# Query, key and value projections as products of rounded parts, and an expert stage of 135 turns

## What was changed

The inputs and weights of the query, key and value projections are split: y and the weights are rounded to float32r, the rests y_low and w_low are written by VectorE, and each float32 product becomes three (high with high, high with low, low with high). The four tiles y, y_low, w_high and w_low lie where the expert gate weights are loaded, and these are now loaded later, together with the up weights. The stages of some jobs and the order of jobs on every engine are new. The expert stage has 135 turns, 7 ahead of the loop; TensorE's loop body there holds 64 turns and not 16.

```diff
@@ sizes
-NBLK = -(-BLOCKS // XBUF) * XBUF
+NBLK = BLOCKS
+FIRST_BLOCKS = NBLK % XBUF or XBUF
 STAGE_NAMES = [
     "ld_x y",
-    "st_k st_q k q sk1 sq1 sk2 sq2 a_k a_q ck0 cq0 ck1 cq1 g_k g_q",
-    "ld_k0 ld_q ld_k1 v ms0 ms1 ms2 ms3 ms4 ms5 ms6 ms7 ms8 ms9 ms10 ms11 ms12 ms13 ms14 vlin rm0 rm1 rm2 rm3 "
-    "rm4 rm5 rm6 rm7 rm8 rm9 rm10 rm11 rm12 g_v",
-    "ld_mx ms15 mt st0 st1 st2 st3 pv0 st4 pv1 st5 st6 st7 pv2 rm13 rm14 rm15 mxs mxr exp0 exp1 exp2 exp3 ov0 "
-    "ov1 exp4 exp5 exp6 exp7",
-    "ld_res pv3 tr0 tr1 aro wo i f norm0 norm1 resid ov2 ov3 a_at g_o",
-    "h x1 gsum gsum1 info cum hm hs a_i a_f ln a_x1 dec gates",
-    "st_x1 hid lg hf lgc top a_hid",
-    "rank ranks places aex",
+    "st_k st_q k q yl sk1 sk2 sq1 sq2 a_k a_q ck0 ck1 cq0 cq1 g_k g_q",
+    "ld_k0 ld_q ld_k1 v ms0 ms1 ms2 ms3 ms4 ms5 ms6 ms7 ms8 ms9 ms10 vlin rm0 rm1 rm2 rm3 rm4 rm5 rm6 rm7 rm8 "
+    "rm9 rm10",
+    "ld_mx ms11 ms12 ms13 ms14 ms15 mt st0 st1 st2 st3 pv0 st4 st5 pv1 rm11 rm12 rm13 rm14 rm15 mxs mxr exp0 "
+    "exp1 exp2 ov0 exp3 exp4 g_v",
+    "ld_res st6 st7 pv2 pv3 tr0 tr1 aro wo norm0 norm1 resid exp5 ov1 exp6 ov2 exp7 ov3 a_at g_o",
+    "st_x1 i f h x1 gsum gsum1 info cum a_i a_f ln a_x1",
+    "lg hid hm hs hf lgc dec a_hid gates",
+    "rank top ranks places aex",
     "scat"]
 STAGES = {name: stage for stage, names in enumerate(STAGE_NAMES) for name in names.split()}
 DEPTH = max(STAGES.values())
@@ -80,8 +81,8 @@
 DRAIN = NB - 1 + 4
-JOBS = ["k", "q", "v", "pv3", "mt", "tr0", "tr1", "rank", "h", "hid", None, "pv0", "pv1", "aro", "lg", "x1",
-        "wo", "pv2", "i", "f"]
+JOBS = ["pv2", "i", "f", "k", "v", "mt", "pv3", "q", "tr0", "tr1", "h", "rank", None, "pv0", "x1", "lg",
+        "aro", "hid", "wo", "pv1"]
 class Batch:
+        with ExitStack() as inputs:
+            def sb_inputs(name, shape):
+                return inputs.enter_context(nc.sbuf_tensor(name, shape, F32R))
+            y, y_low = sb_inputs("y", [P, 2, 2, NT]), sb_inputs("y_low", [P, 2, 2, NT])
+            w_high_all, w_low_all = sb_inputs("w_high", [P, 6, D]), sb_inputs("w_low", [P, 6, D])
+        w_high, w_low = ([x[:, 2 * n:2 * n + 2] for n in range(3)] for x in (w_high_all, w_low_all))
...
-        wq, wk, wv = early([2, D]), early([2, D]), early([2, D])
+        w_in = early([6, D])
-        y = early([2, 2, NT])
...
-                    if a.has(1):
-                        sp.wait_ge(v_y.sem, v_y.of(a.back(1)))
+                        sp.wait_ge(v_yl.sem, v_yl.of(a.back(1)))
...
-                if s.i is None and 4 <= s.offset < 4 + PARTS:
-                    load_experts(gate_mem, w_gate, s.offset - 4, gate_w_in)
                 if s.i is None and s.offset == UP_STEP:
                     sp.wait_ge(pe["v"].sem, pe["v"].of(Batch(None, NB - 1)))
                     sp.wait_ge(q_stored.sems[Batch(None, NB - 1).par], q_stored.of(Batch(None, NB - 1)))
                     sp.wait_ge(k_stored.sems[Batch(None, NB - 1).par], k_stored.of(Batch(None, NB - 1)))
+                    for n in range(PARTS):
+                        load_experts(gate_mem, w_gate, n, gate_w_in)
...
+            act.wait_ge(consts_in, CONSTS)
+            act.copy(w_high_all[:], w_in[:]).then_inc(qkv_high, 1)
...
+            v.wait_ge(qkv_high, 1)
+            tt(w_low_all[:], w_in[:], w_high_all[:].bitcast(F32), ALU.subtract).then_inc(qkv_low, 1)
...
+            def inputs_rest(y_):
+                if y_.there:
+                    v.wait_ge(v_y.sem, v_y.of(y_))
+                    for k in range(2):
+                        last = v.scalar_tensor_tensor(out=y_low[:, y_.par, k], in0=x_in[:, k], scalar=g1[:, k, bass.ds(y_.index, 1)],
+                                                      in1=y[:, y_.par, k].bitcast(F32), op0=ALU.mult, op1=ALU.subtract)
+                    last.then_inc(v_yl.sem, 1)
...
                 n = s.batch
+                inputs_rest(n("yl"))
+                row_max(n("rm11"), 11)
...
+            def project_inputs(s, name, n):
+                b = s.batch(name)
+                if b.there:
+                    if not b.has(1):
+                        pe_.wait_ge(qkv_low, 1)
+                    pe_.wait_ge(v_yl.sem, v_yl.of(b))
+                    for free, value in bank_free(s, name):
+                        pe_.wait_ge(free, value)
+                    products = ((w_high[n], y), (w_high[n], y_low), (w_low[n], y))
+                    for c in range(2):
+                        for k in range(2):
+                            for at, (w, x) in enumerate(products):
+                                last = pe_.matmul(bank[name][:, c * NT:c * NT + NT], w[:, k, c * P:c * P + P], x[:, b.par, k],
+                                                  start=(k == 0 and at == 0), stop=(k == 1 and at == 2))
+                    last.then_inc(pe[name].sem, 1)
...
-                    pe_.wait_ge(v_y.sem, v_y.of(m))
+                    pe_.wait_ge(v_yl.sem, v_yl.of(m))
                     for free, value in bank_free(s, "v"):
                         pe_.wait_ge(free, value)
                     for c in range(2):
                         for k in range(2):
-                            last = pe_.matmul(bank["v"][:, c * D:c * D + D], y[:, m.par, k, c * P:c * P + P], wv[:, k],
-                                              start=(k == 0), stop=(k == 1))
+                            for at, (w, x) in enumerate(((w_high[2], y), (w_low[2], y), (w_high[2], y_low))):
+                                last = pe_.matmul(bank["v"][:, c * D:c * D + D], x[:, m.par, k, c * P:c * P + P], w[:, k],
+                                                  start=(k == 0 and at == 0), stop=(k == 1 and at == 2))
                     last.then_inc(pe["v"].sem, 1)
...
             def step(s):
-                x1_of, y_of = (lambda z: x1[:, z.par]), (lambda z: y[:, z.par])
-                max_scores(s, 15)
-                project(s, "k", wk, y_of, v_y)
-                project(s, "q", wq, y_of, v_y)
-                values(s)
-                max_scores(s, 0)
-                outputs(s, 3)
-                turn_maxima(s)
-                max_scores(s, 1)
-                max_scores(s, 2)
-                turn_outputs(s, 0)
-                max_scores(s, 3)
-                turn_outputs(s, 1)
-                max_scores(s, 4)
-                max_scores(s, 5)
-                scores(s, 0)
-                ranks(s)
-                scores(s, 1)
-                project(s, "h", wh, x1_of, v_x1)
-                max_scores(s, 6)
-                turn(s, "hid", lambda z: hid, v_hid)
-                scores(s, 2)
-                max_scores(s, 7)
-                scores(s, 3)
-                max_scores(s, 8)
-                outputs(s, 0)
-                scores(s, 4)
-                max_scores(s, 9)
-                outputs(s, 1)
-                turn(s, "aro", lambda z: o_rope, g_o)
-                scores(s, 5)
-                logits(s)
-                max_scores(s, 10)
-                turn(s, "x1", x1_of, v_x1)
+                x1_of = lambda z: x1[:, z.par]
+                scores(s, 6)
                 max_scores(s, 11)
-                project(s, "wo", wo, lambda z: o_T, a_at)
-                scores(s, 6)
+                scores(s, 7)
                 max_scores(s, 12)
-                scores(s, 7)
                 outputs(s, 2)
                 project(s, "i", wi, x1_of, v_x1)
                 max_scores(s, 13)
                 max_scores(s, 14)
                 project(s, "f", wf, x1_of, v_x1)
+                max_scores(s, 15)
+                project_inputs(s, "k", 1)
+                values(s)
+                turn_maxima(s)
+                max_scores(s, 0)
+                max_scores(s, 1)
+                outputs(s, 3)
+                project_inputs(s, "q", 0)
+                max_scores(s, 2)
+                max_scores(s, 3)
+                scores(s, 0)
+                turn_outputs(s, 0)
+                scores(s, 1)
+                max_scores(s, 4)
+                turn_outputs(s, 1)
+                project(s, "h", wh, x1_of, v_x1)
+                ranks(s)
+                max_scores(s, 5)
+                max_scores(s, 6)
+                scores(s, 2)
+                scores(s, 3)
+                outputs(s, 0)
+                turn(s, "x1", x1_of, v_x1)
+                max_scores(s, 7)
+                max_scores(s, 8)
+                logits(s)
+                turn(s, "aro", lambda z: o_rope, g_o)
+                scores(s, 4)
+                turn(s, "hid", lambda z: hid, v_hid)
+                project(s, "wo", wo, lambda z: o_T, a_at)
+                scores(s, 5)
+                max_scores(s, 9)
+                max_scores(s, 10)
+                outputs(s, 1)
...
-            per_loop = 2 * XBUF
-            for k in range(XBUF):
-                ffn(*(Batch(None, k - n, NBLK, XBUF) for n in range(3)), k == XBUF - 1)
-            with pe_.Fori(0, (NBLK - XBUF) // per_loop) as i:
+            per_loop = 8 * XBUF
```

(108 more changed lines are left out.)

## What the kernel has to compute

```python
x = x + attn(cond(x, cond_1024))          # q, k, v = y @ Wq.T + bq, ...
#   q, k, v = apply_rope(...); probs = softmax(q k.T / 4); out = apply_rope(probs @ v, -rope) @ Wo.T + bo
h = cond2(x)                              # forget, input and candidate projections, two running sums
out = x + ffn(h)
#   top 2 of 8 experts for each token: silu(h @ gate_w[e]) * (h @ up_w[e]) @ down_w[e], weighted
```

## The kernel as it stood

| | before |
|---|---|
| median of 3 runs | 1709.04 us |
| profiled execution, its own time | 1707.11 us |
| its span in the trace | 1705.1 us |
| TensorE (PE) busy | 1579.2 us, 93% |
| VectorE (DVE) busy | 1334.9 us, 78% |
| ScalarE (ACT) busy | 1125.9 us, 66% |
| GpSimd (POOL) busy | 907.1 us, 53% |
| mean granted TensorE clock | 0.975 |

### Its profile

One profiled execution on the slowest core, in us unless ns is written; L12 is line 12 of the kernel. 1 busy time (PEld: TensorE's weight loads), 2 busy tenths in 40 slices (PEclk: granted clock), 3 DMA queues, 4 the chain that ended last, 5 costly groups with the idle time before them and its releaser, 6 DMA issues.

```text
span 1705.1 us, 38764 instructions
## 1 busy us (share of the span) xinstructions
PE 1579.2 (93%) x10530; PEld 1241.0 (73%) x10531; DVE 1334.9 (78%) x2888; ACT 1125.9 (66%) x1948; POOL 907.1 (53%) x807
## 2 busy tenths in 40 slices
PE   3899999999999999999999848999999999999997
PEld 3467777777777777767676637888888888888886
DVE  3677898989898989898998677777677767767775
ACT  2467787878787878787787854555555555555554
POOL 3465778677777777777776441333333333333333
PEclk8799999999999999999999969999999999999999
DMA  5556545464545464546455252333333333333332
GB/s 167 118 124 162 148 125 140 123 139 113 143 113 142 110 152 109 151 103 148 113 140 182 92 183 50 56 57 54 57 55 53 57 57 55 53 57 57 54 54 34
DMA packets 144485, 174.83 MB, mean 103 GB/s; under 512 B 18096, under 2 KB 128944, under 8 KB 139440
## 3 DMA queue, kind: packets, MB, share of 16 engines
q1 hardware_dynamic: 118128, 137.94, 31.0%
q0 software_dynamic: 25728, 35.67, 12.7%
q10 hardware_dynamic: 576, 0.56, 0.1%
HBM read 102.98 MB, written 70.59 MB: 102 GB/s over the span
## 4 chain that ended last, share of the span: by engine, by line
PE 71%; DVE 13%; issue 6%; DMA 4%; SPq 2%; ACT 1%; POOL 1%; DVEq 0%; POOLq 0%; ACTq 0%
PE ps_job L1478 14%; PE ps_st L1712 11%; PE ps_st L1737 11%; PE ps_job L1749 7%; PE ps_job L1506 5%; DVE mx L1068 4%; PE ps_sm L1543 4%; PE ps_job L1753 4%; PE ps_sm L1728 3%; DMA scores_mem<-q_parts 3%; PE ps_st L1524 3%; PE ps_job L1565 3%; DVE mid_mem L1038 2%; PE ps_sm L1721 2%; PE ps_job L1491 2%
## 5 line engine op out<-in xcount | busy, mean ns | idle before, releaser
L757 POOL DMA_INDIRECT out_rows<-ysb,xb x136 | 211.6, 1556 | 472.1 <-DVE ysb L1421 418.6
L1068 DVE TENSOR_REDUCE mx<-ps_sm 128x2 f32<-128x512 f32 x512 | 337.8, 682 | 19.5 <-PE ps_sm L1543 17.9
L1007 ACT CAST wd_parts<-wd_all 128x1024 fp32r x136 | 142.5, 1048 | 289.5 <-PE ps_job L1753 289.5
L1038 DVE TENSOR_TENSOR wd_parts<-wd_all,wd_parts 128x1024 fp32r<-128x1024 f32 x136 | 166.7, 1226 | 183.6 <-ACT wd_parts L1007 183.3
L797 ACT ACTIVATE att_mem<-ps_st 128x1024 f32<-128x1024 f32 x256 | 249.4, 1033 | 5.7 <-PE ps_st L1524 5.2
L1543 PE MATMUL ps_sm<-scores_mem 96*128 96x256 bf16 x1024 | 191.9, 280 | 42.1 <-DVE mx L1068 27.2
L1737 PE MATMUL ps_st<-wu_high,xb_T 128*128 x544 | 204.4, 417 | 3.4 <-DVE wu_low L1038 3.4
L1712 PE MATMUL ps_st<-wg_high,xb_T 128*128 x544 | 194.2, 397 | 6.3 <-issue 5.0
L718 POOL DMA_INDIRECT sorted_rows<-hrow,slots x128 | 137.1, 1071 | 86.0 <-issue 46.0
L1478 PE MATMUL ps_job<-mid_mem 128*128 128x256 f32 x752 | 180.8, 383 | 0.0
L1543 PEld LDWEIGHTS ps_sm<-scores_mem 96*128 96x128 bf16 x1024 | 87.9, 101 | 102.3 <-DVE mx L1068 60.2
(11 more groups left out here) (211 smaller groups left out, 3609.4 us busy)
## 6 DMA issues: line engine op xcount, KB each, us to landing
scores_mem<-k_parts SPq DMA_DIRECT2D x384, 64.0 KB, 5.5
xb<-sorted_rows SPq DMA_DIRECT2D x136, 136.0 KB, 2.1
k_parts<-stage_mem SPq DMA_DIRECT2D x32, 384.0 KB, 2.7
q_parts<-stage_mem SPq DMA_DIRECT2D x32, 384.0 KB, 3.0
scores_mem<-q_parts SPq DMA_DIRECT2D x32, 384.0 KB, 4.5
stage_mem<-in_xT SPq DMA_DIRECT2D x32, 256.0 KB, 2.7
scores_mem<-q_parts SPq DMA_DIRECT2D x32, 256.0 KB, 5.4
mid_mem<-in_xT SPq DMA_DIRECT2D x32, 256.0 KB, 5.3
```

The lines of the kernel that those rows point to most:

```text
L757: pool.indirect_dma_start(out=out, out_offset=bass.IndirectOffsetOnAxis(ap=xb[:, n.par, ROW_ID:ROW_ID + 1].bitcast(U32), axis=0), in_=ysb[ ...
L1007: act.copy(wd_parts[:, :, 0], wd_all[:, bass.ds(column, 2 * FF)].rearrange("p (k d) -> p k d", k=4)).then_inc(f_wh.sem, 1)
L1038: return v.tensor_tensor(o, a, b, op)
L1068: v.tensor_reduce(mx[:, :, h], ps_sm[h % 2][:], AX.X, ALU.max).then_inc(v_max.sem, 1)
```

## A guess before measuring

TensorE paces the steps before, VectorE would be fuller after, and TensorE bounds the expert stage. 1709 - 22 (steps) - 6 (one turn) - 3 (loop ends) + 2 (drain) = 1680 us, range 1661 to 1700.

## On the chip

New time over old: 1.0366, so slower.

The kernel after takes 1772.75 us (median of 4 runs, 1770.28 to 1774.40) against 1709.04 us: 1.0366 times the time of before, 95% interval 1.0348 to 1.0383. It is slower by 64 us. The profiled execution took 1772.02 us, with a span of 1770.2 us.

A forecast was written before the change was run, and what follows sets the result against it.

The forecast's parts named there:

- TensorE's load falls by 1.0 us a step: Steps before the expert stage: 36 rounded products, 4.2 us, replace twelve float32 ones, 5.2 us; TensorE's load becomes 26.6 us.
- VectorE's load rises to 27.0 us a step and is then the fuller engine: Steps: writing y_low adds two VectorE operations of 480 ns, 0.96 us, to its load of 26.0 us.
- With the new orders the step stands 1.1 us above VectorE's load, 28.1 us: Steps: the step shortens from 28.8 to 28.1 us, 0.7 us over about 31 steps, 22 us gained.
- the slack of before: Steps of the kernel before: the step stood 1.2 us above TensorE's load.
- The way to slower: Steps: VectorE's added operations and the projections' wait for y_low stretch the step by 0.6 us, 1721 us; slower: 0.06.
- The drain takes 2 us more: Drain after the steps: it gets more work and the gate weights arrive later, costing 2 us.
- The expert stage gives 9 us: TensorE-bound expert stage: one turn fewer, 6 us, and six of eight loop ends dropped, 3 us.

The follow-up runs named there:

- the six variants: The kernel after with: orders of before; float32 products; gap filled; one GpSimd operation less; attention output's turn three or two jobs later on TensorE. 1705.12 to 1870.13 us.
- Four short gaps: The kernel after with the turn of the attention output two jobs later on TensorE, some VectorE and ScalarE jobs moved to match: 1745.01 us, 1.0209 of before.

## Review

### Why the prediction was wrong

**The cause.** The kernel became 64 us slower because the new orders close a chain that is longer than any engine's work: query product on TensorE, copy on ScalarE, rotation of the query and then of the attention output on GpSimd, turn of that output on TensorE. It takes 10.6 us from the end of the query product, and TensorE's order had 8.8 us of other work for that time. So TensorE stands idle for 1.8 us in each step, and 1.4 us behind that gap begin nearly four microseconds in which the granted clock is 0.57. The step grew from 28.9 to 30.7 us. With the stages and orders of before and everything else of the change kept, the kernel took 1705.12 us and not 1772.75. With one 1.7 us operation of GpSimd's left out of the chain it took 1711.84 us. With the gap filled by 15 unread products the low clock went and the kernel took 1740.69 us. The Trainium skill, TensorE: Matmul & The Clock Gate, section "HAM oscillation — how this bites in real kernels", describes a kernel whose array falls back to the lower clock at a wait that returns in every pass, so that the cost is paid each time. The trace agrees in kind: the output projection's median record is 634 ns in the kernel after, with the gap in each step, and 379 ns before the change.

**TensorE's load falls by 1.0 us a step.** Right in direction, too large: key and value products run at 0.126 us each, the query's twelve in 1.5 us, so 4.6 us in place of 5.2, a fall of 0.6 us.

**VectorE's load rises to 27.0 us a step and is then the fuller engine.** Right where the orders of before were kept: 187.6 of 200 us in a step of 28.9 is 27.1 us. It binds harder than I said: with those orders the step only fell by 0.1 us by its first and last turn of the maxima, and the kernel by 4.4 us, for TensorE's wait for maxima grew from 12.1 to 19.1 us in 400 us.

**With the new orders the step stands 1.1 us above VectorE's load, 28.1 us.** This is the step of the prediction that failed, and it carried 22 us of the forecast gain. The step became 30.7 us. I took the step as the fullest engine's load plus the slack of before, although every engine's order was rewritten. The order decides which chains run from one engine to another and back, and such a chain can be longer than every load: in the kernel after each engine was less busy than before. The diff showed the query product moved behind the values, the turn of the maxima, two maxima and an attention product; between it and the turn of the attention output TensorE has 8.8 us of work, where before it was 14.7 us from one to the other. The durations of GpSimd's eight operations on the query and the attention output were in the trace of before, 8.4 us in all. They would have shown that a gap comes and only half of its size, 0.9 us by estimate: in the kernel after the same eight took 9.3 us. In the orders of before, gaps of that length left the clock at 1.00. Nor is it the query alone. GpSimd rotates the key first and waited 0.5 us for the query behind it, so with the query product moved forward again, and nothing else, an estimated 1.3 us of the gap would be left. That was not tried.

**The way to slower.** I had it at 1721 us, through VectorE and the wait of the projections for y_low, with a chance of 6%. That way was not the one: no product waited for y_low between 400 and 800 us, and in the new orders with float32 products and no y_low at all the kernel took 1791.77 us, 19 us more than with the rounded ones.

**The clock.** It was in no term. The output projection takes 3.5 us at the low clock, from its first start to the next job's, and 1.7 us at the full one, which over 31 steps is an estimated 54 us. Filling the gap gave back 32 us of them; waits for VectorE's maxima, 0.4 us a step, came up in its place.

**The drain takes 2 us more.** It took 12.9 us more, and 9.5 us of that is one wait. SyncE issues the gate and up weights (8.4 MB) at 988.2 us and the last maxima, two transfers of 8 KB, at 1002.6. These land behind the weights, 10.3 us after their issue. TensorE waits 10.9 us for them, where before the longest such wait was 1.4 us. With the orders of before and the same later load the wait was 2.8 us and the drain 79.4 us against 77.0: there the maxima were issued 22 us after the weights and not 14. So with the orders of before the later load costs 2.4 us, about what I forecast, and the rest comes with the new orders.

**The expert stage gives 9 us.** It gave 0.2 us in the profile of after; in those of the six variants the stage lay between 1.1 us longer and 4.1 us shorter than before (681.8 to 676.6 us against 680.7). I had counted 30 matmuls to a turn; there are 26, and a turn is (1688.1 - 1024.4) / 135 = 4.9 us. From first to last gate product 3.5 us were won. The large loop body took its part back: of 9 waits for issue, together 5.0 us and none over 0.7, 3 were left, together 4.2 us, but one of them at the loop's end is 3.7 us, and the products behind it run slow:

```profile
1436.35 0.79 PE L1767 MATMUL ps_st<-wg_high,xb_T 128*128 x1 [3.73 <-issue]
1436.93 0.63 PE L1767 MATMUL ps_st<-wg_low,xb_T 128*128 x1
```

That GpSimd's adds then end 3.3 us later behind the last gate product is read from the two traces, and its cause stays open.

### What to carry to other kernels

Where a change rewrites the orders of a software pipeline, don't add up loads: take each chain that leaves an engine and comes back to it within a step, sum its durations, and compare the sum with the work that the first engine's order has in between. If that work is shorter, the difference is a gap in every step, and on TensorE the clock behind it may cost as much again, as here 1.7 us behind 1.8. Four short gaps of together 1.8 us were cheaper here than the one long gap, by 28 us. Take the chains that are nearly as long too, since the next one binds as soon as the first is mended. Before a job is moved to fill a gap, look at what its own bank or operand waits for.

### What the runs showed of the hardware

The gaps that brought the clock down and those that did not lie close together. A gap of 1.8 us in a step brought it to 0.57 for some four microseconds, beginning 1.4 us behind the gap, and it did so step after step: 13 such gaps in 400 us, and a median of 634 ns for the 104 records of the projection behind them. Gaps of 0.9 to 1.0 us in the orders of before, 0.5 us with the shorter chain, and four of 0.3 to 0.8 us in one step left it at 1.00.

The two-input operation of VectorE that writes y_low, 128 x 256, took 468 ns in the orders of before, 693 ns in the kernel after, 972 ns with the gap filled and 1014 ns with the shorter chain. It is the same instruction; what differs in the traces is what GpSimd runs beside it. In the kernel after a subtraction of VectorE, 681 ns before, took 1751 ns (another of the same size fell from 1379 to 682 ns), and one case of both engines reads:

```profile
529.60 1.75 DVE L1055 TENSOR_TENSOR stage_mem<-stage_mem 128x512 f32<-128x512 f32 x1
```

beside GpSimd's operation from 529.08, which took 1.72 us where its like beside no such neighbour took 1.27. The Trainium skill, GPSIMD Engine Reference, section "1. Specifications", says that GpSimd shares its SBUF interfaces with VectorE and contends with VectorE's instructions of two SBUF inputs; these durations agree with it. An order thus also sets how long the operations last: both 1.72 us operations of GpSimd's timeline in the kernel after, on the query and on the attention output, lie in the chain that set the step. The first took 1.27 us before the change, the second 1.72 us there too, and 1.28 us with the stages and orders of before and the rounded products kept.
